# Norms of two attention layers' first batch made in the stages ahead, row broadcasts moved there, query-key weights awaited by themselves

## The edit

`Front` is made general: it takes its buffers from a given room, the number of tiles whose statistics it makes, and the kind of norm. The token mixer uses one for a0 (statistics of all 16 tiles, each after its copy into h, norm of the first batch), the down projection of the quantised layer one for a1 (12 tiles, norm and pe of the first batch). ScalarE gets a tiny Sqrt at the end of the token mixer's copies, and the deviation stands between the fourth and fifth of the nine weight copies. The bias rows of both layers are broadcast in these stages. In the attention stages the query-key products wait for their own weights alone, the value product for the other two. VectorE reads the first two products ahead of the second batch's norm. In a1 four tile copies of the first normed batch into x are added between the tiles of the first step. For a1 the statistics of the last four tiles are made behind the value products.

```diff
-def token_mixer(k, c, h, w0, w1):
+def token_mixer(k, c, h, w0, w1, behind):
...
@@ -240,6 +240,9 @@
             nc.gpsimd.partition_broadcast(s["wd"][:, :], s["wd"][0:1, :], P).then_inc(s["wb"], 1)
             pool.wait_ge(s["wb"], 1)
             maker.gpsimd(pool)
+            pool.wait_ge(s["c_made"], 1)
+            pool.wait_ge(w1.early_loaded, w1.early_loads)
+            w1.spread(behind["wb"])
...
                                             s["wd"][:, d * C:(d + 1) * C], ALU.mult).then_inc(s["wk"], 1)
             quantiser.vector(dve)
             maker.vector(dve)
+            for t in range(NT):
+                dve.wait_ge(s["y_free"], t + 1)
+                behind.sums(dve, h, t, t + 1)
+            behind.moments()
+            behind.variances(dve)
+            behind.normalise(dve, h)
...
-            quantiser.scalar(act)
+            nc.scalar.activation(s["warm"][:, :], c.eps[:, 0:1], ACT.Sqrt)
+            for n in range(9):
+                if n == 4:
+                    behind.deviation(act, c)
+                quantiser.copy(act, n)
...
-FRONT = 2 * TPB
+FRONT_COLUMNS = TPB * C + sum(cols for _, cols, _ in NORM_BUFFERS)
 
 
 class Front(dict):
 
 
-    def __init__(self, k, ctx, name, w):
+    def __init__(self, k, name, w, room, pre, tiles):
         super().__init__()
-        self.k, self.w = k, w
-        for n, cols, dt in NORM_BUFFERS + [("first", TPB * C, F32)]:
-            self[n] = ctx.enter_context(k.nc.sbuf_tensor(f"{name}_front_{n}", [P, cols], dt))
+        self.k, self.w, self.pre, self.tiles = k, w, pre, tiles
+        at = 0
+        for n, cols, dt in [("first", TPB * C, F32)] + NORM_BUFFERS:
+            self[n] = room[:, at:at + cols]
+            at += cols
         for n in ("dve", "wb", "var", "sd", "v2", "sd2", "xn"):
             self[n] = k.nc.alloc_semaphore(f"{name}_front_{n}")
-
-    def statistics(self, dve, src):
+        self.chain = None
+
+    def sums(self, dve, src, first, last):
+        self.chain = self.chain or Chain(dve, self["dve"])
+        for t in range(first, last):
+            one = self.k.nc.vector.bn_stats(self["stt"][:, t * 6:(t + 1) * 6], src[:, t * C:(t + 1) * C])
+        self.chain.mark(one)
+
+    def moments(self):
         nc = self.k.nc
-        self.chain = Chain(dve, self["dve"])
-        for t in range(FRONT):
-            last = nc.vector.bn_stats(self["stt"][:, t * 6:(t + 1) * 6], src[:, t * C:(t + 1) * C])
-        self.chain.link(last)
-        for t in range(FRONT):
+        self.chain.settle()
+        for t in range(self.tiles):
             last = nc.vector.bn_aggr(self["mv"][:, 2 * t:2 * t + 2], self["stt"][:, t * 6:t * 6 + 6])
         last.then_inc(self["var"], 1)
 
+    def statistics(self, dve, src):
+        self.sums(dve, src, 0, self.tiles)
+        self.moments()
+
     def variances(self, dve):
-        nc, ch = self.k.nc, self.chain
+        nc, ch, n = self.k.nc, self.chain, self.tiles
         dve.wait_ge(self["sd"], 1)
-        ch.link(nc.vector.reciprocal(self["rsv"][:, 0:FRONT], self["sdv"][:, 0:FRONT]))
-        one = self["mv"][:, 0:2 * FRONT].rearrange("p (t s) -> p t s", s=2)[:, :, 1]
-        ch.link(nc.vector.tensor_tensor(self["var2"][:, 0:FRONT], one, self["rsv"][:, 0:FRONT], ALU.mult))
-        nc.vector.tensor_tensor(self["var2"][:, 0:FRONT], self["var2"][:, 0:FRONT], self["rsv"][:, 0:FRONT], ALU.mult
-                                ).then_inc(self["v2"], 1)
+        ch.link(nc.vector.reciprocal(self["rsv"][:, 0:n], self["sdv"][:, 0:n]))
+        if self.pre == "affine":
+            one = self["mv"][:, 0:2 * n].rearrange("p (t s) -> p t s", s=2)[:, :, 1]
+            ch.link(nc.vector.tensor_tensor(self["var2"][:, 0:n], one, self["rsv"][:, 0:n], ALU.mult))
+            nc.vector.tensor_tensor(self["var2"][:, 0:n], self["var2"][:, 0:n], self["rsv"][:, 0:n], ALU.mult
+                                    ).then_inc(self["v2"], 1)
+
+    def centred(self, src):
+        nc = self.k.nc
+        for t in range(TPB):
+            last = nc.vector.tensor_scalar(self["first"][:, t * C:(t + 1) * C], src[:, t * C:(t + 1) * C],
+                                           self["mv"][:, 2 * t:2 * t + 1], self["rsv"][:, t:t + 1], ALU.subtract, ALU.mult)
+        return last
 
     def normalise(self, dve, src):
         nc, ch = self.k.nc, self.chain
         to = self["first"]
-        for t in range(TPB):
-            last = nc.vector.tensor_scalar(to[:, t * C:(t + 1) * C], src[:, t * C:(t + 1) * C],
-                                           self["mv"][:, 2 * t:2 * t + 1], self["rsv"][:, t:t + 1], ALU.subtract, ALU.mult)
-        ch.mark(last)
-        dve.wait_ge(self["sd2"], 1)
-        ch.link(nc.vector.reciprocal(self["rsv2"][:, 0:FRONT], self["var2"][:, 0:FRONT]))
-        dve.wait_ge(self["wb"], self.w.spreads)
-        for t in range(TPB):
-            last = nc.vector.scalar_tensor_tensor(to[:, t * C:(t + 1) * C], to[:, t * C:(t + 1) * C],
-                                                  self["rsv2"][:, t:t + 1], self.w.gamma[:, :], ALU.mult, ALU.mult)
-        ch.link(last)
-        to = copy_rows(to[:, :], C)
-        nc.vector.tensor_tensor(to, to, self.w.beta[:, None, :].to_broadcast([P, TPB, C]), ALU.add
-                                ).then_inc(self["xn"], 1)
+        last = self.centred(src)
+        if self.pre == "pe":
+            ch.link(last)
+            dve.wait_ge(self.w.early_loaded, self.w.early_loads)
+            last = nc.vector.tensor_tensor(to, to, self.w.pe[:, :], ALU.add)
+        if self.pre == "affine":
+            ch.mark(last)
+            dve.wait_ge(self["sd2"], 1)
+            ch.link(nc.vector.reciprocal(self["rsv2"][:, 0:self.tiles], self["var2"][:, 0:self.tiles]))
+            dve.wait_ge(self["wb"], self.w.spreads)
+            for t in range(TPB):
+                last = nc.vector.scalar_tensor_tensor(to[:, t * C:(t + 1) * C], to[:, t * C:(t + 1) * C],
+                                                      self["rsv2"][:, t:t + 1], self.w.gamma[:, :], ALU.mult, ALU.mult)
+            ch.link(last)
+            rows = copy_rows(to, C)
+            last = nc.vector.tensor_tensor(rows, rows, self.w.beta[:, None, :].to_broadcast([P, TPB, C]), ALU.add)
+        last.then_inc(self["xn"], 1)
 
     def deviation(self, act, c):
-        nc = self.k.nc
+        nc, n = self.k.nc, self.tiles
         act.wait_ge(self["var"], 1)
-        nc.scalar.activation(self["sdv"][:, 0:FRONT], self["mv"][:, 0:2 * FRONT].rearrange("p (t s) -> p t s", s=2)[:, :, 1],
+        nc.scalar.activation(self["sdv"][:, 0:n], self["mv"][:, 0:2 * n].rearrange("p (t s) -> p t s", s=2)[:, :, 1],
                              ACT.Sqrt, bias=c.eps[:, 0:1]).then_inc(self["sd"], 1)
 
     def second_deviation(self, act, c):
-        nc = self.k.nc
+        nc, n = self.k.nc, self.tiles
         act.wait_ge(self["v2"], 1)
-        nc.scalar.activation(self["var2"][:, 0:FRONT], self["var2"][:, 0:FRONT], ACT.Sqrt, bias=c.eps[:, 0:1]
+        nc.scalar.activation(self["var2"][:, 0:n], self["var2"][:, 0:n], ACT.Sqrt, bias=c.eps[:, 0:1]
                              ).then_inc(self["sd2"], 1)
...
-                return front["first"][:, :]
+                return front["first"]
...
             def v_pair(b, a):
+                if b == 0 and a == 0:
+                    pe.wait_ge(w.loaded, w.loads)
...
-            pe.wait_ge(w.loaded, w.loads)
+            pe.wait_ge(w.qk_loaded, 16)
...
+            def first_copy(j):
+                at = slice(j * C, (j + 1) * C)
+                return nc.vector.tensor_copy(x[:, at], front["first"][:, at])
...
             def between_tiles(x, kt):
                 b, g = x.b, x.g
-                if x.n == 0 and front is not None:
-                    one = normalise_tile(0, kt)
+                if x.n == 0 and front is not None and pre is not None:
+                    if twice:
+                        one = normalise_tile(0, kt)
+                    else:
+                        one = first_copy(kt)
                     if kt == TPB - 1:
...
-            dve.wait_ge(w.loaded, w.loads)
+            dve.wait_ge(w.qk_loaded, 16)
...
-            if front is not None:
+            if front is not None and not twice:
+                normalise_end(1, one)
+                qk_rest(0, 2)
+                qk_low(0, 1)
+                qk_rest(0, 3)
+                qk_low(0, 2)
+                qk_low(0, 3)
+            elif front is not None:
...
                 key_row(0)
             v_pair(0, 0)
             v_pair(0, 1)
-            if front is not None:
-                stats(FRONT, NT)
-                deviations(FRONT, NT, 0)
-                second_deviations(FRONT, NT, 0)
+            if front is not None and front.tiles < NT:
+                stats(front.tiles, NT)
+                deviations(front.tiles, NT, 0)
...
-            if front is not None:
+            if front is not None and front.tiles < NT:
                 act.wait_ge(s["var"], 1)
```

(65 more changed lines are left out.)

## The computation

```python
h = _L0_tok_ref(x, L0_tok_weight, L0_tok_weighted_sum)
h = h + _L0_attn_ref(_layernorm(h), ...)   # 16 heads of 16, top-64 keys of a causal key score
h = h + _L0_ffn_ref(_layernorm(h), ...)    # int4 weights, 16-bit activations
h = h + _L1_attn_ref(_layernorm(h), ...)   # adds pe first, 16 heads, norm of its own at the end
...
def _layernorm(x, axis=-1, eps=1e-05):
    m = jnp.mean(x, axis=axis, keepdims=True)
    v = jnp.var(x, axis=axis, keepdims=True)
    return (x - m) / jnp.sqrt(v + eps)

# in both attentions, x being the normed h (plus pe in L1):
q = (x @ Wq.T + bq);  k = (x @ Wk.T + bk);  v = (x @ Wv.T + bv)
```

## The kernel as it stood

| | |
|---|---|
| time, median of 3 runs | 2065.82 us (2065.2 to 2067.39) |
| the profiled execution: time, span | 2067.2 us, 2065.5 us |
| PE (TensorE matmul) busy | 1792.5 us, 87% |
| PEld (weight load) busy | 991.9 us, 48% |
| DVE (VectorE) busy | 1429.9 us, 69% |
| ACT (ScalarE) busy | 854.7 us, 41% |
| POOL (GpSimd) busy | 259.3 us, 13% |
| PE, DVE, ACT, POOL busy in 75.5 to 80 us | 0.00, 3.95, 1.58, 2.04 us |
| the same in 80 to 88 us | 1.97, 0.85, 1.17, 1.12 us |
| the same in 610 to 616 us | 0.00, 5.11, 1.58, 3.06 us |
| granted clock in 75.5 to 80, 80 to 88, 610 to 616, 616 to 624 us | 0.84, 0.50, 0.87, 0.50 |

### One profiled run, no edit

The page is one execution under the profiler, slowest core; times in us unless marked ns, Lnnn a source line. Parts: engine busy times, 40 slices in busy tenths (PEclk is TensorE's granted clock), DMA queues, the critical chain, the costliest instruction groups (busy, mean ns, idle before and its releaser), DMA issues. The chain is left out here.

```text
span 2065.5 us, 24243 instructions
## 1 busy us (share of the span) xinstructions
PE 1792.5 (87%) x8391; PEld 991.9 (48%) x8452; DVE 1429.9 (69%) x2808; ACT 854.7 (41%) x1458; POOL 259.3 (13%) x341
## 2 busy tenths in 40 slices
PE   7779989798188999989999989979978899899797
PEld 6534545443063333334445555657744455444365
DVE  5377787554867777769786549669977666489625
ACT  1245445456815666671220013522235555532332
POOL 3002012100000211211110000000003345200200
PEclk9889999999597999999999999989998999999899
DMA  6142121000005212310000010000024323000000
GB/s 222 38 98 70 54 77 47 1 1 0 10 21 122 69 54 77 108 33 4 1 0 1 0 47 0 1 21 1 0 65 92 91 77 98 1 1 0 0 11 31
DMA packets 88860, 85.00 MB, mean 41 GB/s; under 512 B 13717, under 2 KB 83875, under 8 KB 88484
## 3 DMA queue, kind: packets, MB, share of 16 engines
q1 hardware_dynamic: 88740, 83.46, 14.6%
HBM read 62.44 MB, written 20.97 MB: 40 GB/s over the span
## 5 line engine op out<-in xcount | busy, mean ns | idle before, releaser
L1351 ACT ACTIVATE a_pt<-a_ps 128x512 f32<-128x512 f32 (+1 forms) x608 | 327.1, 579 | 267.9 <-PE a_ps L736 133.3
L1042 DVE TENSOR_REDUCE a_nmf<-a_ps 128x2 f32<-128x1024 f32 (+2 forms) x224 | 253.8, 1145 | 82.6 <-PE a_ps L719 41.9
L719 PE MATMUL a_ps<-a_ks_,a_qs 96*128 96x512 bf16 (+3 forms) x768 | 253.1, 342 | 46.4 <-DVE a_nmf L1042 13.2
L736 PE MATMUL a_ps<-a_qs,a_ks_ 128*128 128x512 bf16 (+3 forms) x711 | 228.0, 327 | 5.0 <-POOL a_qs L1406 1.9
L2296 PE MATMUL m_r_ps<-m_wq,m_r_xfb 128*128 128x512 f32 x384 | 177.0, 608 | 2.7 <-DVE m_r_prod L2624 2.7
L757 PE MATMUL a_ps<-a_pt,a_vsb 128*32 128x512 f32 (+3 forms) x1536 | 164.3, 500 | 7.6 <-POOL a_pt L1413 4.5
L736 PEld LDWEIGHTS a_ps<-a_qs,a_ks_ 128*128 128x128 bf16 x768 | 74.9, 98 | 180.8 <-ACT a_pt L1351 84.3
L1406 POOL COPY a_qs<-a_mrow 32x2048 bf16<-32x2048 bf16 x48 | 91.5, 1905 | 520.2 <-ACT a_mrow L1283 520.1
L1032 DVE CUSTOM_DVE_ANT_0 a_ps<-a_ps,a_maskb 128x128 f32<-128x128 f32 (+3 forms) x256 | 118.8, 520 | 37.6 <-PE a_ps L719 28.7
L719 PEld LDWEIGHTS a_ps<-a_ks_,a_qs 96*128 96x128 bf16 x768 | 74.5, 99 | 121.7 <-DVE a_nmf L1042 44.4
L624 PE MATMUL a_ps<-a_xfb,a_wqk 128*128 128x512 f32 x192 | 98.0, 647 | 15.9 <-DVE a_wks L1129 6.0
(11 more groups left out here) (515 smaller groups left out, 3430.8 us busy)
## 6 DMA issues: line engine op xcount, KB each, us to landing
a_qs<-a_scratch SPq DMA_DIRECT2D x288, 64.0 KB, 2.9
a_ks_<-a_scratch SPq DMA_DIRECT2D x288, 64.0 KB, 2.9
a_scratch<-a_hib SPq DMA_DIRECT2D x48, 128.0 KB, 1.8
a_scratch<-a_midb SPq DMA_DIRECT2D x48, 128.0 KB, 1.8
a_scratch<-a_lob SPq DMA_DIRECT2D x48, 128.0 KB, 1.7
tok_x1b<-in_xT SPq DMA_DIRECT2D x2, 2048.0 KB, 9.3
m_wq<-in_m_wqkv SPq DMA_DIRECT2D x1, 3072.0 KB
tok_x0b<-in_xT SPq DMA_DIRECT2D x4, 512.0 KB, 6.8
```

Source lines behind the costliest of these rows:

```text
L719: mm = nc.tensor.matmul(s.ps[:, bank, o:o + W], qs[x.g][0:R, j * T + t * P:j * T + (t + 1) * P], ks[x.g][0:R, j * T:j * T + W], start=True ...
L736: mm = nc.tensor.matmul(s.ps[:, bank, o:o + W], ks[x.g][:, j * T + kt * P:j * T + (kt + 1) * P], qs[x.g][:, j * T + q0:(j + 1) * T], start ...
L1042: nc.vector.tensor_reduce(nm[x.par][:, first:first + n_], scores, AX.X, ALU.max).then_inc(s["mx"], 1)
L1351: nc.scalar.activation(to, copy_rows(s.ps[:, bank, 0:heads * (T - q0)], T - q0), ACT.Exp).then_inc(s["ex"], 1)
```

## Timing with the edit

The kernel needs nearly the same time, 0.39% less.

| | before | changed |
|---|---|---|
| median of 7 runs each | 2067.07 us (2064.14 to 2075.88) | 2059.62 us (2055.75 to 2063.32) |
| profiled execution: time, span | 2067.2 us, 2065.5 us | 2059.79 us, 2058.1 us |
| ratio of the times | | 0.9961, 95% interval 0.9947 to 0.9975 |

The change makes the kernel 8 us faster (2067.07 x 0.0039), with 5 to 11 us as the interval. Over its seven runs the base's median lies 1.25 us above the 2065.82 us of the first three.

What follows compares the result with a forecast made beforehand. Nothing overlaps where the change acts: TensorE idles while norm, broadcasts and weights are made ready. From 2065.8 us, 9 us for a0 and 2 us for a1 gave 2054.8 us, range 2051.3 to 2058.5 us.

Steps and rivals of the forecast that it cites:

- That a0 holds the gain, about 9 us: Into a0: first query-key product 7.7 us earlier, the 1.81 us wait before the second product pair falls too; 9 us carried.
- That the broadcasts are the gate: Into a0: broadcasts begin at 86.03 us after 6.16 us of idle GpSimd, weights follow, so first product waits until 88.12 us.
- That the mixer ends 2 us later: Token mixer: table load of 1.28 us, tiny Sqrt and deviation among weight copies add 2 us, ending at 77.4 us.
- turning and copying: Into a0: 2.6 us after a stage start of 0.3 us, putting the first product at about 80.4 us.
- That a1 brings 2 us: Into a1: products start 3.7 us earlier, less some 1.5 us for second norm and up to 1 us for copies.
- the query-key load is the gate: Into a1: with the norm ready, the query-key load alone limits; products start at about 615.3 us, 3.7 us earlier.
- The second batch's norm: In a1: 2.6 us of norm moves between second and third reading, giving back some 1.5 us.
- The four tile copies: In a1: the added tile copies cost up to 1 us.
- That TensorE might keep its full clock in both places: First eight products in a0 and a1: idle for less time, TensorE could gain some 2 us more in each.
- The strongest other way, about 2067 us, by a longer mixer and a disturbed a1: Longer mixer and a1's shifted DRAM exchange eat the gain; about 2067 us; chances: within 0.2% 0.05, slower 0.02.

## Looking back

### Why the prediction was right in direction and missed its range

The main cause of the measured gain of 7.45 us is that the row broadcasts of the first attention layer (a0) left its stage together with the norm and statistics. The range was missed because the second attention layer (a1), forecast at 2 us of gain, brought none. Before, GpSimd changed its configuration at 80.0 us and could broadcast only at 86.0 us, though the rows had long been loaded (in the changed kernel their last load lets the broadcasts go at 52.15 us). GpSimd was idle for 5.77 to 6.16 us there in all three kernels that broadcast in a0; VectorE makes the weights ready behind the broadcasts, and TensorE's first query-key product started at 88.12 us. Changed, it starts at 79.29 us.

- **That a0 holds the gain, about 9 us.** Right. Counted from the mixer's last copy into h, the first mask-and-maximum instruction comes after 48.81 instead of 58.50 us, 9.7 us earlier. With only the part of the change for this layer the kernel took 2057.89 us beside 2069.04 us of before, ratio 0.9948 (0.9934 to 0.9962).
- **That the broadcasts are the gate.** Right, with a second gate close behind. With norm and statistics in the mixer and only the broadcasts back in a0, the kernel took 2074.73 us beside 2069.04 us, ratio 1.0024 (1.0012 to 1.0036): the whole gain was gone. Why it was even 5 us slower than before is not fully known: its first product came 1.0 us later behind the last copy into h, and the rest is open. With the broadcasts alone moved it took 2064.07 us beside 2068.74 us, ratio 0.9983 (0.9973 to 0.9992), with 5.0 us of the 9.7 us. The rest needs the norm and statistics moved too: TensorE's first product comes 17.75 us behind the last copy into h before, 12.52 us with the broadcasts moved and 8.64 us with both.
- **That the mixer ends 2 us later.** Nearly right: 77.1 instead of 75.3 us, and 1.5 of these 1.8 us lie behind its last copy into h. It was forecast that turning and copying would still take 2.6 us; they took 1.7 us. TensorE had been idle for 1.5 us only and turned the batch in 1.06 us at a granted clock of 1.00; before it had been idle for 5.9 us and took 1.97 us at 0.50. So the first product came at 79.3 and not at 80.4 us.
- **That a1 brings 2 us.** This is the step that failed. The first product there does start 3.3 us earlier, as forecast (9.20 and 5.89 us behind the last tile; 3.7 us was said). What ended last ahead of it before was the turned batch and not the weight loads, for which VectorE waited 0.46 us only; with the norm moved the query-key load is the gate, as forecast, with a wait of 4.8 us. But the first maximum reduction starts only 0.3 us earlier (35.33 and 35.02 us), and in the second step 0.67 us are lost. With only the part of the change for this layer the kernel took 2068.30 us beside 2069.04 us, ratio 1.000 (0.999 to 1.001). Four things were under-priced or not seen:
  1. The second batch's norm, now between the second and third reading of a product, was priced at 1.5 us. It costs 1.2 us by the start of the value products, ahead of which TensorE now stands idle for 1.92 us. The granted clock over these products was 0.68 instead of 1.00, and they took 5.38 instead of 3.72 us. This 1.66 us was not in the sum. All four kernels with that order had 5.38 us, and the four without it 3.69 to 3.79 us. With the norm behind all four readings the first reduction came 1.5 us earlier, after 33.53 us.
  2. The four tile copies were priced at up to 1 us, and cost 0.67 us. Four kernels with copies between the tiles had 15.50 or 15.51 us from GpSimd's second to its third copy of shift rows (one such copy stands in each attention step), four without had 14.83 us. One copy runs beside a copy of GpSimd and takes 2.01 instead of 0.28 us.
  3. Behind the first two lies the exchange of query and key rows through DRAM, which kept half of the 3.0 us that the norm behind all four readings won.
  4. The row broadcasts of a1, moved into the stage ahead, were priced at nothing. They ran beside two VectorE instructions there, which took 1.36 instead of 0.91 us, and the second run of TensorE's products in that stage started 0.45 us later. All five kernels with these broadcasts moved show it, 15.51 us between the starts of the two runs, and the three without have 15.06 or 15.07 us.
- **That TensorE might keep its full clock in both places.** It depends on the run in a0: the sixteen product instructions took 8.94 us in the changed kernel and 7.33 us in the kernel with only the first layer's part, the same up to there, where the granted clock was 1.00 from 78 us on. In a1 it did in none of five traces: 9.96 us in the changed kernel, at a clock of 0.53 in the first 6 us, behind 4.0 us of waiting for the weights.
- **The strongest other way, about 2067 us, by a longer mixer and a disturbed a1.** Its second half, lost gain in a1, is what happened. The longer mixer costs 1.5 us and not the gain.
- **The number.** Forecast was 2065.8 - 11 = 2054.8 us, up to 2058.5 us; measured was 2059.62 us. Of the 4.8 us, the sum's wrong a1 term is about 2.85 us: a gain of 2 us was forecast, and in this pair of traces 0.85 us were lost, 125.35 against 124.50 us from the first product of the stage ahead to the third copy of shift rows. Another 1.25 us is the base, 2067.07 us in these runs. The a0 term was 0.4 us too small (9 us forecast, 9.4 us at the first mask-and-maximum instruction). What is left, about 1 us, is of the size by which untouched stages differ: at the end of the expert mixture the lead in the traces falls by 1.9 us, where the granted clock was 1.00 before and 0.66 after. In the six other kernels, which don't touch that place either, it was 0.66 to 0.83, so it was the trace of before that was favoured there. The Trainium skill, "TensorE: Matmul & The Clock Gate", section "What's actually happening", calls the number of slow matmuls at a start run-variable; the runs here agree, with 7.33 and 8.94 us for the same sixteen instructions. The range left no room for such differences of 1 to 2 us, where runs of before alone lay from 2064.14 to 2075.88 us.

That the part for a1 is worse than nothing is not shown by the times: 2057.89 us without it and 2059.62 us with it were not measured side by side, and the intervals of their ratios overlap. The traces show that it wins no time. From the first product of the stage ahead to the third copy of shift rows, three kernels with this part as it is took 124.95 to 125.40 us and the three without it 123.55 to 124.50 us.

### What to carry to other kernels

Ask of a wait put down to "issue" on GpSimd what was issued just ahead: a first custom instruction such as a broadcast can cost 6 us that no data explains, and it is worth moving to where GpSimd is idle anyway. An earlier start of TensorE is worth only what reaches the next joint: follow it through the next readings of PSUM, and price a new idle gap of 2 us with the products behind it at a lower clock (here 5.38 instead of 3.72 us). Count from a point ahead of everything that was moved: a count from the end of the stage ahead hides what the moved work costs there. When a copy is added to VectorE, or a broadcast to GpSimd, look at what the other engine does at the same moment, and place it in a wait that exists.

### What the runs showed of the hardware that was not expected

- Norm and statistics moved without the broadcasts made the kernel slower (2074.73 beside 2069.04 us), though they take some 9 us of VectorE's work out of a0's start: here the engine that was not the gate gave nothing back.
- The second batch's query-key products of a0, sixteen instructions at the same place in every kernel, took 7.28 us in the trace of before and 8.37 to 8.97 us in the seven others, one of them with a0's norm and broadcasts as before (8.47 us). A single profile of the base can be the lucky one, so a loss there would have been put down to the change wrongly.
- A VectorE copy of 128x256 took 0.28 us alone and 2.01 us beside a GpSimd copy of 1.89 us, in the same place in all four kernels whose copies stand between the tiles (2.01 or 2.02 us).
- One attention step of a0, with the same work, took 20.60 us at a granted clock of 1.00 or 23.38 us at 0.85. Four of eight traces have one such slow step, in one of two places, and they are of kernels with different edits.
- Two VectorE instructions on 128x768 16-bit values took 0.55 and 0.36 us alone, and 0.77 and 0.59 us beside two row broadcasts of GpSimd, in all five kernels that have them together.
